# A Mamba block's chunk loop: exponentials one chunk ahead, taps a round behind, and dt folded into the decays' exponent

**Trace summary.** One profiled execution on the slowest core, in us unless ns is written; L12 is line 12 of the kernel. 1 busy time (PEld: TensorE's weight loads), 2 busy tenths in 40 slices (PEclk: granted clock), 3 DMA queues, 4 the chain that ended last, 5 costly groups with the idle time before them and its releaser, 6 DMA issues.

```text
span 1861.7 us, 31205 instructions
## 1 busy us (share of the span) xinstructions
PE 1606.7 (86%) x9354; PEld 1337.9 (72%) x9354; DVE 1245.3 (67%) x2797; ACT 970.2 (52%) x2046; POOL 655.5 (35%) x727
## 2 busy tenths in 40 slices
PE   3578778788999989999999987999999999858795
PEld 2345444677788878888888886788888888746584
DVE  6677474678965666667666675766676666758485
ACT  3355354355533376666666754656676566523242
POOL 5133235533333332223222312332232322355652
PEclk9789788899999999999999998999999999979897
DMA  3000001100010330000000000010000000231243
GB/s 108 1 1 1 0 1 46 63 12 14 5 21 1 80 98 1 23 23 23 23 0 23 6 18 23 1 47 1 23 23 23 9 14 6 91 119 58 95 134 130
DMA packets 78383, 64.53 MB, mean 35 GB/s; under 512 B 16656, under 2 KB 72704, under 8 KB 78288
## 3 DMA queue, kind: packets, MB, share of 16 engines
q1 hardware_dynamic: 74544, 53.08, 10.1%
q0 software_dynamic: 3744, 10.26, 1.5%
HBM read 44.89 MB, written 18.43 MB: 34 GB/s over the span
## 4 chain that ended last, share of the span: by engine, by line
PE 63%; DVE 18%; issue 6%; ACT 5%; DVEq 3%; POOL 3%; DMA 1%; POOLq 0%; ACTq 0%; SPq 0%
PE psum L53 10%; PE psum L55 10%; PE psum L54 10%; PE psum L1691 6%; PE psum L1704 3%; PE psum L1707 3%; PE psum L1705 3%; PE psum L1681 3%; PE psum L1683 3%; PE psum L1682 3%; DVE table_leaves L589 2%; DVE mamba_conv_sum L1127 2%; POOL moe_slots_x L2172 2%; DVE mamba_mixed L1149 2%; PE psum L999 1%
## 5 line engine op out<-in xcount | busy, mean ns | idle before, releaser
L1887 POOL TENSOR_SCALAR attn_probs<-attn_probs,attn_inverse 128x128 f32<-128x128 f32 (+7 forms) x256 | 191.9, 750 | 533.8 <-DVE attn_inverse L1838 533.7
L1755 ACT ACTIVATE attn_pt_hi<-psum 128x512 fp32r<-128x512 f32 (+3 forms) x384 | 185.1, 483 | 168.3 <-PE psum L1691 168.2
L1760 ACT ACTIVATE attn_probs<-attn_probs,attn_neg_max 128x128 f32<-128x128 f32 (+7 forms) x256 | 198.4, 775 | 142.2 <-DVE attn_neg_max L1810 140.6
L1806 DVE TENSOR_TENSOR attn_pt_lo<-psum,attn_pt_hi 128x512 fp32r<-128x512 f32 (+3 forms) x384 | 211.6, 552 | 41.3 <-ACT attn_pt_hi L1755 38.6
L1691 PE MATMUL psum<-ident,attn_probs 128*128 128x128 f32 x1152 | 192.9, 277 | 17.8 <-DVE x_tok L1846 11.9
L1810 DVE CUSTOM_DVE_ANT_0 attn_probs<-psum,attn_mask 128x128 f32<-128x128 f32 (+7 forms) x256 | 192.5, 753 | 15.6 <-PE psum L1683 5.7
L1704 PE MATMUL psum<-attn_pt_hi,attn_v_hi 128*128 128x512 f32 (+3 forms) x384 | 161.4, 420 | 23.5 <-DVE attn_pt_lo L1806 13.7
L1691 PEld LDWEIGHTS psum<-ident,attn_probs 128*128 128x128 f32 x1152 | 142.7, 142 | 43.8 <-issue 12.9
L417 POOL TENSOR_TENSOR gated_h_lo<-gated_hidden,gated_h_hi 128x512 fp32r<-128x512 f32 x56 | 79.5, 1420 | 161.2 <-ACT gated_h_hi L402 161.2
L1707 PE MATMUL psum<-attn_pt_hi,attn_v_lo 128*128 128x512 f32 (+3 forms) x384 | 134.9, 351 | 0.0
L1681 PE MATMUL psum<-attn_k_hi,attn_q_hi 128*128 128x512 f32 (+3 forms) x384 | 132.1, 344 | 2.7 <-DVE attn_neg_max L1810 2.5
(11 more groups left out here) (380 smaller groups left out, 4773.8 us busy)
## 6 DMA issues: line engine op xcount, KB each, us to landing
moe_xrow<-moe_slots_x SPq DMA_DIRECT2D x46, 129.0 KB, 2.1
moe_slots_x<-attn_z_raw SPq DMA_DIRECT2D x4, 1032.0 KB, 12.9
attn_qkv_raw<-in_L_attn_W_Q_dram SPq DMA_DIRECT2D x32, 128.0 KB, 2.2
attn_qkv_raw<-in_L_attn_W_K_dram SPq DMA_DIRECT2D x32, 128.0 KB, 2.5
attn_qkv_raw<-in_L_attn_W_V_dram SPq DMA_DIRECT2D x32, 128.0 KB, 2.6
attn_wo_raw<-in_L_attn_W_O_dram SPq DMA_DIRECT2D x16, 256.0 KB, 3.1
moe_weights_raw<-_L_ffn_gate_up_proj_dram SPq DMA_DIRECT2D x8, 512.0 KB, 6.3
x_in<-_attn_hidden_states_dram SPq DMA_DIRECT2D x4, 512.0 KB, 5.6
```

What stands on the lines that cost most here:

```text
L1760: act.activation(probs_view(e), probs_view(e), ACT.Exp, bias=stat(neg_max, e), scale=-1.0, accum_out=stat(sums, e)).then_inc(exp_done, 1)
L1806: dve.tensor_tensor(lo, work_view(e), hi.bitcast(F32), ALU.subtract).then_inc(work_done, 1)
L1887: pool.tensor_scalar(probs_view(e), probs_view(e), stat(inverse, e), 1.0, ALU.mult, ALU.mult).then_inc(probs_ready, 1)
```

**Starting point.**

| | before |
|---|---|
| median of 3 runs | 1858.89 us (1858.15 to 1863.1) |
| profiled execution, own time | 1863.42 us |
| its span | 1861.7 us |
| TensorE busy in the span | 1606.7 us (86%) |
| VectorE busy | 1245.3 us (67%) |
| ScalarE busy | 970.2 us (52%) |
| GpSimd busy | 655.5 us (35%) |
| mean granted TensorE clock | 0.939 |

**Task.**

```python
zxbcdt = x @ in_proj_w
z, xb, Bc, Cc, dt = jnp.split(zxbcdt, ...)
xBC = jax.nn.silu(causal_depthwise_conv(jnp.concatenate([xb, Bc, Cc], -1), conv_w, conv_b))   # 4 taps
dt = jax.nn.softplus(dt + dt_bias)
A = -jnp.exp(A_log)
# ssd_chunked(x_h * dt, dt * A, B_h, C_h), by chunks of 128:
dAc = jnp.cumsum(dA, axis=-1)
seg = dAc[..., :, None] - dAc[..., None, :]
Lm = jnp.where(mask, jnp.exp(seg), 0.0)
Y_diag = jnp.einsum('bcqhn,bcshn,bhcqs,bcshp->bcqhp', Cm, Bm, Lm, xdt)
decay_states = jnp.exp(dAc[..., -1:] - dAc)
states = jnp.einsum('bcqhn,bhcq,bcqhp->bchpn', Bm, decay_states, xdt)
# scan: new = states + exp(dAc[..., -1]) * carry
Y_off = jnp.einsum('bcqhn,cbhpn,bhcq->bcqhp', Cm, prevs, jnp.exp(dAc))
y = Y_diag + Y_off + D * x_h
y = rmsnorm(y * jax.nn.silu(z), norm_w)
out = y @ out_proj_w
```

**Patch.** dt no longer multiplies the score in the mix: its logarithm (of dt, at least 1.2e-38) is added to the bias of the decays' exponentials, so a decay holds dt, the mix is one product for each group of 4 heads (512 columns), and the decayed xb for the state takes the decay alone. The shared event list goes: each engine has its own order for rounds `n` from 0 to 16, through both sequences without emptying. Decay rows, mask and exponentials of chunk `n + 1` are done in round `n`; chunk 0's lie in the opening. The convolution's taps for blocks projected in round `n - 1` are done in round `n`. The output of chunk `n - 1` follows the scores of chunk `n`, and its sum of squares goes to another bank ahead of the product. The blocks are spread 3, 3, 2, 2 over four rounds, the feed one part a round over the last four, and the norm's steps to the last three rounds.

```diff
+    SPREAD = ((0, 1, 6), (2, 3, 7), (4, 5), (8, 9))
+    FEED_AT = {CHUNKS + 4: 0, CHUNKS + 5: 1, CHUNKS + 6: 2, CHUNKS + 7: 3}
+    NORM_STATS, NORM_APPLY, NORM_BANK = TILES - 2, TILES - 1, 2
...
+        dve.tensor_scalar(t[:, :, :], step_dt[:, :, :], SMALLEST, None, ALU.max)
...
+        dve.wait_ge(done["dt_log"], 2)
         dve.wait_ge(done["sums_ready"], 1)
-        dve.tensor_scalar(minus_cum[:, :, :].rearrange("p t h -> p (t h)"), s.psum[:, 1, 0:TILES * HEADS], -1.0, None,
-                          ALU.mult).then_inc(done["sums_copied"], 1)
+        dve.scalar_tensor_tensor(exponent[:, :, :].rearrange("p t h -> p (t h)"), s.psum[:, 1, 0:TILES * HEADS], -1.0,
+                                 l[:, :, :].rearrange("p t h -> p (t h)"), ALU.mult, ALU.add).then_inc(done["sums_copied"], 1)
...
+        act.wait_ge(done["dt_done"], 1)
+        act.activation(dt_l[:, :, :], dt_t[:, :, :], ACT.Ln).then_inc(done["dt_log"], 1)
...
+        decay_rows(0)
+        for block in opening:
+            project(block)
+            if block[1] == 0:
+                add_mask(0)
+        for n in range(TILES + 1):
+            if n < TILES:
+                turn_and_scores(n)
+            if n + 1 < TILES:
+                decay_rows(n + 1)
+            if n == TILES:
                 norm_next["turn"](pe, 0, NORM_BANK)
+            if n:
+                output(n - 1)
+            if n + 1 < TILES:
+                add_mask(n + 1)
+            if n < TILES:
+                values_and_state(n)
+                for block in blocks_of(n):
+                    project(block)
...
+        for n in range(TILES + 1):
+            if n < TILES:
+                copy_rows(n)
+            if n + 1 < TILES:
+                exp_rows(n + 1)
+                exp_decay(n + 1)
+            earlier, new = convs_of(n - 1), convs_of(n)
+            for block in earlier[0:1]:
+                conv_tanh(block)
+            if n < TILES:
+                split_gated(n)
+            for block in new[0:1]:
+                take_conv(block)
+            for block in earlier[1:]:
+                conv_tanh(block)
+            for block in new[1:]:
+                take_conv(block)
+            for block in gates_of(n):
+                gate_tanh(block)
+            if n in FEED_AT:
+                feed(FEED_AT[n])
...
-                for h in range(HEADS):
-                    last = dve.scalar_tensor_tensor(mixed[:, c % 2, h, :], decay[:, c % 2, h, :], step_dt[:, tile, h:h + 1],
-                                                    s.psum[:, 2 + h // REP, h % REP * P:(h % REP + 1) * P], ALU.mult, ALU.mult)
-                last.then_inc(done["mixed"], 1)
...
+            for g in range(2):
+                heads = slice(REP * g, REP * (g + 1))
+                last = dve.tensor_tensor(mixed[:, n % 2, heads, :], decay[:, n % 2, heads, :],
+                                         s.psum[:, 2 + g, :].rearrange("p (r q) -> p r q", r=REP), ALU.mult)
+            last.then_inc(done["mixed"], 1)
...
+        for n in range(TILES + 1):
+            earlier = convs_of(n - 1)
+            dve.drain()
+            if n < TILES:
+                mix(n)
+            if n == TILES:
+                norm_next["low"](dve, 0, NORM_BANK)
+            if n:
+                take_output(n - 1)
+            for block in earlier[0:1]:
+                conv_taps(block)
+            dve.drain()
+            if n < TILES:
+                take_values(n)
+            for block in earlier[1:]:
+                conv_taps(block)
+            for block in earlier:
+                conv_end(block)
+            for block in gates_of(n):
+                gate(block)
...
+                pool.wait_ge(done["gated_hi"], n + 1)
                 pool.tensor_tensor(gated_lo[:, :, :], gated[:, :, :], gated_hi[:, :, :].bitcast(F32),
                                    ALU.subtract).then_inc(done["gated_lo"], 1)
...
+            if n in FEED_AT:
+                feed(FEED_AT[n])
+            if n - 1 in FEED_AT:
+                feed_down(FEED_AT[n - 1])
```

More of the change, by code:

```diff
@@ L38 @@
 MASKED = -1.0e30
+SMALLEST = 1.2e-38
 QT = SEQ // P
@@ new lines, in mamba_stage, with blocks_of, convs_of, gates_of @@
+    NORM_STATS, NORM_APPLY, NORM_BANK = TILES - 2, TILES - 1, 2
+    def blocks_of(n):
+        group = n // TG + 1
+        return [(group, m) for m in SPREAD[n % TG]] if group < GROUPS else []
+    def convs_of(n):
+        return [b for b in blocks_of(n) if b[1] < XBC_BLOCKS] if n >= 0 else []
+    def gates_of(n):
+        return [b for b in blocks_of(n) if b[1] >= XBC_BLOCKS]
+    def conv_at(block):
+        return block[0] * XBC_BLOCKS + block[1]
+    def gate_at(block):
+        return block[0] * Z_BLOCKS + block[1] - XBC_BLOCKS
@@ new lines, in mamba_stage, with bank_of, bank_free @@
+    opening = [(0, m) for m in range(IP)]
+    ring = [*opening, *(user for n in range(TILES + 1) for user in ([("out", n - 1)] if n else []) + (blocks_of(n) if n < TILES else []))]
+    projects = [user for user in ring if user[0] != "out"]
+    def bank_of(user):
+        return s.psum[:, 6 + ring.index(user) % 2, :]
+    def bank_free(pe, user):
+        at = ring.index(user)
+        if at < 2:
+            return
+        old = ring[at - 2]
+        if old[0] == "out":
+            pe.wait_ge(done["out_done"], old[1] + 1)
+        elif old[1] < XBC_BLOCKS:
+            pe.wait_ge(done["evacuated"], conv_at(old) + 1)
+        else:
+            pe.wait_ge(done["gate_done"], gate_at(old) + 1)
@@ L935, in tensor @@
         pe.wait_ge(done["masks"], 4)
[L937 to L977, removed]
@@ new lines, in project, with turn_and_scores @@
+        def project(block):
+            group, m = block
+            bank_free(pe, block)
+            for k in range(KD):
+                last = three_passes(pe, bank_of(block), pair_at(w["in"], slice(None), k, slice(m * P, (m + 1) * P)),
+                                    pair_at(s.act, slice(None), k, slice(group * GROUP, (group + 1) * GROUP)),
+                                    k == 0, k == KD - 1)
+            last.then_inc(done["projected"], 1)
+        def turn_and_scores(n):
+            par, q = chunk_at(n)
+            pe.wait_ge(done["state_done"], n + 1)
+            pe.wait_ge(done["conv_done"], XBC_BLOCKS * (n // TG + 1))
+            pe.wait_ge(done["xb_copied"], n)
+            for k in range(2):
+                last = pe.transpose(s.psum[:, 4, k * P:(k + 1) * P], xbc[:, par, k, q], s.ident[:, :])
+            last.then_inc(done["turned"], 1)
+            pe.wait_ge(done["mixed"], n)
+            for g in range(2):
+                rows = slice(g * STATE, (g + 1) * STATE)
+                last = pe.matmul(s.psum[:, 2 + g, :].rearrange("p (r q) -> p r q", r=REP), xbc[rows, par, 1, q],
+                                 xbc[rows, par, 2:XBC_BLOCKS, q], start=True, stop=True)
+            last.then_inc(done["scores_ready"], 1)
@@ new lines, in decay_rows, with add_mask @@
+        def decay_rows(n):
+            pe.wait_ge(done["steps"], n // QUADS + 1)
+            pe.wait_ge(done["leaves"], n)
+            quad, _ = rows_of(n)
+            for k in range(2):
+                last = pe.matmul(s.psum[:, k, :], s.ones[quad, :].bitcast(F32R),
+                                 steps[quad, REP * k:REP * (k + 1), :].rearrange("p h q -> p (h q)"),
+                                 start=True, stop=True)
+            last.then_inc(done["rows_ready"], 1)
+        def add_mask(n):
+            pe.wait_ge(done["row_exp"], n + 1)
+            for k in range(2):
+                last = pe.matmul(s.psum[:, k, :].rearrange("p (r q) -> p r q", r=REP), ident_b[:, :],
+                                 mask[:, :].unsqueeze(1).to_broadcast([P, REP, P]), start=False, stop=True,
+                                 skip_group_check=True)
+            last.then_inc(done["masked"], 1)
@@ new lines, in values_and_state @@
+        def values_and_state(n):
+            pe.wait_ge(done["mixed"], n + 1)
+            pe.wait_ge(done["c_scaled"], n + 1)
+            pe.wait_ge(done["xb_copied"], n + 1)
+            pe.wait_ge(done["y_taken"], n)
+            pe.wait_ge(done["out_var"], n)
+            for g in range(2):
+                rows = slice(g * HEAD, (g + 1) * HEAD)
+                pe.matmul(s.psum[rows, 5, :], xb_tok[:, n % 2, 0, rows],
+                          mixed[:, n % 2, REP * g:REP * (g + 1), :].rearrange("p r q -> p (r q)"), start=True, stop=False,
+                          skip_group_check=True)
+            for r in range(REP):
@@ L978, in step @@
                 for g in range(2):
                     rows = slice(g * STATE, (g + 1) * STATE)
[L980 to L988, removed]
@@ L1032, in tensor @@
-        sequences(pe, step)
+                    last = pe.matmul(s.psum[rows, 5, r * P:(r + 1) * P], state[rows, r, :], c_scaled[rows, n % 2, r, :],
+                                     start=False, stop=True, skip_group_check=True)
```

(183 more changed lines are left out.)

208 lines of the change are left out of this document (34 added, 174 removed).

**Effect.** Change in run time: -0.69%.

The changed kernel took 1846.99 us (median of 4 runs, 1846.61 to 1848.38) against 1858.52 us before: a ratio of 0.9931, 95% interval 0.9914 to 0.9948. It is faster, by 11.5 us, a third of the forecast. The profiled execution took 1848.38 us, its span 1846.7 us. By the page VectorE was busy 1238.5 us in it (1245.3 before) and TensorE 1600.7 (1606.7), so little work went away; what changed is how the chunk loop is filled.

The account below looks back on a forecast made before the run. It took one chain through TensorE, VectorE and ScalarE as the bound, no engine full. Savings of 11 + 16 + 5 + 4 - 0.5, about 36 us, gave 1822 us, 8 times in 10 between 1803 and 1841.

Parts of the forecast that it names:

- the mix's gain: On the chain in every chunk, eight pieces of 342 ns become two products of 682 ns: 2.7 to 1.4 us.
- The crossing between the two sequences: Mix of chunk 7 to that of chunk 8: 24.6 us falls to some 14 without emptying the pipeline; counted as 11.
- 1.5 us for each of the other eleven rounds with projections: Chunk loop apart from the crossing: shorter mix, and exponentials off the chain, save 1.5 us a round, 16 us in all.
- The way to a slower kernel that the forecast named: Banks emptied after the gated split, taps before take-values: twelve rounds at 18.5 us, about 1875 us; slower given 0.03.
- The opening: Before the first mix: the opening hides chunk 0's exponentials, saving 5 us.
- The second logarithm: The added logarithm, of dt, costs about 0.5 us against the gain.
- The last three rounds and the tail: Last four chunks gain little; with the tail, where the norm moves earlier, 4 us saved.
- The reason given for a small gain: Last chunks: GpSimd's feed of next-stage weights stands between one chunk's low part and the next's scaled C.

**Why the prediction was right in direction and three times too high in size.**

The forecast was 36 us off 1858.9 (1822 us, range 1803 to 1841); the kernel took 1847.0 us, 11.5 us faster. The largest single cause of the shortfall is that the new order runs VectorE's taps (the convolution's multiply-adds, three for each block that feeds the convolution) beside GpSimd's products, which stretch them: about 9.6 us of the loop. The next are the mix's gain, read too large, and an opening and last rounds that gave almost nothing. From the start of the program to the next stage's first product the profiled execution has 13.5 us less, most of it in the crossing between the two sequences (8.1 us), and that divides as follows.

**The crossing between the two sequences** was put at 11 us less, since the pipeline no longer empties there. It is 8.1 us: 24.6 us from the mix of chunk 7 to that of chunk 8 before, 16.5 after. The mechanism was right; the new round was taken as 14 us and is 16.5. With GpSimd's products replaced by fills that read nothing and last at least as long, it took 14.7 us, so most of the miss is the stretching of taps again.

**The step that failed: 1.5 us for each of the other eleven rounds with projections, 16 us in all.** They became 4.5 us shorter together (176.8 to 172.4 us). The step counted the mix's gain in full in every round and left the taps at their old length. Two things are in this.

First a size. The mix was read as eight pieces of 342 ns each, 2.7 us, against two of 682, a gain of 1.4. The pieces overlap: from first start to last end they took 2.16 us, and the two products 1.28. (The chain of before, with six pieces in 1.55 us, had shown it.) The gain is 0.88 us a chunk, 14 us over 16 chunks. In the old order that was fully on the chain: with the two products and dt's logarithm alone, and every engine's order as before, the kernel took 1844.1 us (ratio 0.9925, 0.9903 to 0.9948), with the loop 16.9 us shorter and these eleven rounds 11.4. This part alone brings as much as the whole change.

Second, and this is the main cause, the new order gives back on VectorE what it saves elsewhere. The rounds with taps became rounds of VectorE's own work: in one of 15.30 us it is busy 13.40. And the taps, which the forecast left at their old length, got longer. They now run beside GpSimd's low part, scaled C, skip term and steps (the product from which the decay rows are made). 54 taps of the loop took 44.5 us before and 59.3 after, 59.45 with the new order and the old arithmetic, 47.78 with the new arithmetic in the old order; a tap alone takes 0.75 us, one beside the low part 1.64, one beside the steps 2.23. With those products on GpSimd, all but the steps, replaced by zero fills (values left out), the 54 taps took 42.9 us, the nine rounds with taps (eight of the eleven, and the crossing) 13.4 us less, and the kernel 1831.6 us. With each fill repeated until GpSimd worked as long as with the products or longer, the taps still took only 44.7 us and the nine rounds 9.6 us less (1839.2 us, ratio 0.9888, 0.9866 to 0.991, which lies clear of the change's 0.9914 to 0.9948). So about 9.6 us went into taps stretched by what GpSimd reads, not by how long it works: 7.8 of them in eight of the eleven rounds, 1.8 in the crossing.

The trace agrees with the Trainium skill on this (SBUF — State Buffer, section "Who interferes with whom"): a VectorE instruction with two inputs in SBUF contends with a GpSimd instruction that reads SBUF, not with one that only writes it. Both the tap's inputs are in SBUF, and with fills in place of the products the taps' mean fell from 1.10 to 0.83 us. The mix has one input in PSUM, and its products took 678 to 689 ns throughout the changed kernel.

**The rounds without taps** were not told apart in the forecast. Those that start a group of four take 16.5 us in the new order (chunks 4 and 8), and in them the third projection waits for a bank: TensorE stood 1.26 us for ScalarE's emptying in the round of chunk 8. With ScalarE emptying the first bank of a round ahead of splitting the gated values, the three rounds without taps became 2.5 us shorter, and the others 3.0 us longer; the time stayed where it was (1843.7 us, ratio 0.9929, 0.9902 to 0.9957). The way to a slower kernel that the forecast named, banks emptied late and taps ahead of the values, thus points at waits that are there, but the first is worth little. That taps ahead of the values matter by their place was not tried by itself.

**The opening** was put at 5 us and gave 0.9: the first mix starts at 93.80 instead of 94.71. Chunk 0's exponentials do lie inside it, but they stand on ScalarE ahead of the second block, and the steps and decay rows stand ahead of the first projection. The first tap starts at 65.9 us instead of 62.7, and from there the opening is a row of taps on VectorE as before. The second logarithm, put at 0.5 us against the gain, which no row gave, took 0.31 us on ScalarE, and VectorE's write of the cumulative rows behind it began 0.1 us later (57.41 to 57.53).

**The last three rounds and the tail** were put at 4 us and gave nothing: 34.3 us became 35.9, and from the last mix to the next stage 19.6 became 18.0. The reason given for a small gain is there: the feed (splitting the next stage's weights) on GpSimd stands between one chunk's low part and the next one's scaled C. A second one was missed: the next norm's statistics lie on VectorE ahead of the last mix. GpSimd's timeline of the changed kernel, in the 14.1 us round before that mix:

```profile
304.88 1.27 POOL L1309 TENSOR_TENSOR mamba_gated_lo<-mamba_gated,mamba_gated_hi 128x512 fp32r<-128x512 f32 x1 [3.26 <-ACT mamba_gated_hi L1084]
306.10 0.61 POOL L1261 CAST up_hi<-up_raw 128x512 fp32r<-128x512 f32 x1
306.86 1.28 POOL L1263 TENSOR_TENSOR up_lo<-up_raw,up_hi 128x512 fp32r<-128x512 f32 x1
308.10 1.27 POOL L1270 TENSOR_TENSOR down_lo<-down_raw,down_hi 128x512 fp32r<-128x512 f32 x1
309.32 1.27 POOL L1287 TENSOR_TENSOR mamba_c_scaled<-mamba_xbc,mamba_row_exp 128x512 f32<-128x512 f32 x1
```

And VectorE's timeline of the same kernel, at the end of that round:

```profile
315.36 1.41 DVE L156 BATCH_NORM_STATS2 norm_mlp_stats<-u_tok 128x6 f32<-128x256 f32 x4
...
318.17 0.17 DVE L166 TENSOR_SCALAR norm_mlp_var<-norm_mlp_var 128x4 f32<-128x4 f32 x1
318.50 1.28 DVE L1169 TENSOR_TENSOR mamba_mixed<-mamba_decay,psum 128x512 f32<-128x512 f32 x2 [0.16 <-issue]
```

3.2 us of feed stand ahead of the scaled C, and 3 us of statistics ahead of the mix. The feed costs less than its length: TensorE waited 0.96 us for the scaled C in this round (the group of matmuls that needs it starts at 310.69, the scaled C ends at 310.59), and 2.38 us for the last chunk's, behind the last mix. With the two products in the old order the last three rounds took 29.1 us. All this is read from the trace; that it is the whole difference was not tried.

So the parts of the change do not add up. Order alone, with the old arithmetic, took 1848.5 us (ratio 0.995, 0.9933 to 0.9966); arithmetic alone 1844.1; both 1847.0. In the loop the arithmetic is worth 16.9 us in the old order and 5.4 in the new. The traces suggest why, and it was not tried: TensorE's weight loads stood 13.3 us for a mix in the loop of before, 5.7 with the order alone, and 2.0 in the changed kernel. What holds each of the rounds was not settled one by one.

**What to carry to other kernels.**

Before a gain for each round is multiplied by the rounds, ask which engine will hold the round after the change, and count that engine's work in the new order with its new neighbours: here VectorE's taps met GpSimd's products and lost 9.6 us, 7.8 of them in the rounds from which 16 were forecast. When a change has two parts, run each alone; a gain that was on the chain in the old order can be off it in the new. And read the length of a run of small instructions from first start to last end, not as count times mean: eight times 342 ns was 2.16 us.

**What the runs showed of the hardware.**

A VectorE product of two SBUF tiles went from 0.75 us to 1.64 beside one GpSimd product and to 2.23 beside a longer one, and GpSimd's own scaled C from 1.28 to 1.73 us beside the taps; beside GpSimd fills of the same tiles the 54 taps averaged 829 ns, and 794 with the fills not repeated, against 1098 beside the products.

Eight VectorE pieces of 128 columns took 2.16 us when the factor was read for each partition and 1.67 us when it was a constant (mean of one 342 and 279 ns).
